# Degrees, root and Newton steps moved to the end of the third layer, masks moved between the projections

**Profile.** How to read it: one execution, slowest core, us unless ns; L and a number is a source line. 1 busy time by engine, 2 the same in 40 slices (tenths; PEclk the granted TensorE clock), 3 DMA queues, 4 the chain that set the end, 5 groups by cost and what they waited for, 6 DMA issues and landing times.

```text
span 2276.4 us, 26501 instructions
## 1 busy us (share of the span) xinstructions
PE 2134.1 (94%) x8424; PEld 1471.5 (65%) x8424; DVE 1898.3 (83%) x2815; ACT 1653.6 (73%) x2559; POOL 623.0 (27%) x217
## 2 busy tenths in 40 slices
PE   0699999999999999999999999999999999999997
PEld 0477666776577755776657766677656766577754
DVE  5788879988899888997889978988779988899754
ACT  3689775887758877697767977588775887756574
POOL 0002460015500264012720227102470015500264
PEclk9999999999999999999999999999999999999999
DMA  9234486445844367344764538544476445830101
GB/s 261 91 111 157 107 170 149 138 158 129 173 123 159 129 159 172 113 168 131 166 146 133 175 88 198 124 159 153 108 167 155 133 154 131 177 81 1 38 12 43
DMA packets 357722, 303.85 MB, mean 133 GB/s; under 512 B 25680, under 2 KB 316624, under 8 KB 357584
## 3 DMA queue, kind: packets, MB, share of 16 engines
q1 hardware_dynamic: 334608, 285.37, 46.4%
q10 hardware_dynamic: 22976, 16.79, 3.0%
HBM read 276.89 MB, written 25.17 MB: 133 GB/s over the span
## 4 chain that ended last, share of the span: by engine, by line
PE 73%; DVE 21%; DMA 2%; issue 2%; POOL 1%; ACT 1%; SPq 1%; DVEq 0%; POOLq 0%; ACTq 0%
PE ps_z L993 17%; PE ps_z L888 9%; PE ps_z L890 9%; PE ps_z L881 9%; PE ps_z L892 9%; DVE a_lo L684 8%; PE ps_e L977 5%; PE ps_e L979 4%; PE ps_e L981 4%; DVE ps_e L704 3%; DVE xs_lo L669 2%; PE ps_e L903 2%; DMA first<-in_adj_dram 2%; DVE feat L708 2%; DVE prob L815 2%
## 5 line engine op out<-in xcount | busy, mean ns | idle before, releaser
L684 DVE TENSOR_TENSOR a_lo<-adj_t,a_hi 128x1024 fp32r<-128x1024 f32 x624 | 749.7, 1224 | 79.0 <-ACT a_hi L481 78.2
L481 ACT ACTIVATE a_hi<-adj_t 128x1024 fp32r<-128x1024 f32 x560 | 579.2, 1052 | 179.3 <-PE ps_z L892 177.7
L1027 POOL TENSOR_TENSOR prob<-prob,adj_t 128x2048 f32<-128x2048 f32 (+1 forms) x128 | 479.0, 3742 | 257.5 <-ACT prob L591 257.5
L993 PE MATMUL ps_z<-prob,h_norm 128*128 128x512 f32 x1024 | 459.4, 592 | 11.6 <-issue 10.4
L888 PE MATMUL ps_z<-a_hi,xs_lo 128*128 128x512 f32 x1248 | 435.1, 430 | 27.7 <-DVE a_lo L684 18.4
L1016 POOL TENSOR_TENSOR feat<-feat,bias 128x512 f32<-128x512 f32 x32 | 98.4, 3075 | 1102.4 <-DVE xs_lo L669 1102.4
L890 PE MATMUL ps_z<-a_hi,xs_hi 128*128 128x512 f32 x1248 | 388.1, 392 | 0.0
L892 PE MATMUL ps_z<-a_lo,xs_hi 128*128 128x512 f32 x1248 | 385.7, 390 | 0.0
L993 PEld LDWEIGHTS ps_z<-prob,h_norm 128*128 128x128 f32 x1024 | 192.6, 189 | 215.3 <-issue 206.0
L888 PEld LDWEIGHTS ps_z<-a_hi,xs_lo 128*128 128x128 f32 x1248 | 222.5, 189 | 124.0 <-issue 75.3
L631 DVE STREAM_TRANSPOSE adj_t<-stage 128x1024 f32<-128x1024 f32 x224 | 268.8, 1226 | 19.1 <-POOL prob L1027 12.8
(11 more groups left out here) (88 smaller groups left out, 2147.3 us busy)
## 6 DMA issues: line engine op xcount, KB each, us to landing
deg_rows<-in_adj_dram SPq DMA_DIRECT2D x224, 512.0 KB, 4.3
stage<-in_adj_dram SPq DMA_DIRECT2D x896, 128.0 KB, 3.3
first<-in_adj_dram ACTq DMA_DIRECT2D x32, 256.0 KB, 13.1
first<-in_adj_dram SPq DMA_DIRECT2D x32, 256.0 KB, 14.9
x_dram<-feat SPq DMA_DIRECT2D x32, 256.0 KB, 2.4
feat<-in_x_dram SPq DMA_DIRECT2D x60, 128.0 KB, 3.7
h_dram<-h_rows SPq DMA_DIRECT2D x40, 192.0 KB, 2.1
h_in<-h_dram ACTq DMA_DIRECT2D x120, 64.0 KB, 3.2
```

The source lines that it names most:

```text
L481: nc.scalar.activation(a_hi[BUFFER[u]][:], half_columns(t, h), ACT.Copy).then_inc(s_hi_act, 1)
L684: nc.vector.tensor_tensor(a_lo[BUFFER[u]][:], half_columns(t, h), a_hi[BUFFER[u]][:].bitcast(F32), ALU.subtract).then_inc(s_lo, 1)
L993: last = nc.tensor.matmul(ps_z[g], h_norm[t % 2][:], natural(prob[t % RINGC][:], g), start=t == 0, stop=t == T - 1)
L1027: nc.gpsimd.tensor_tensor(r, r, adj_t[:, t, cols], ALU.mult).then_inc(s_prob, 1)
```

**Old kernel.**

- time, median of 3 runs: 2277.68 us (2277.22 to 2278.64)
- profiled execution: 2278.2 us, span 2276.4 us
- busy: PE 94%, DVE 83%, ACT 73%, POOL 27%
- granted TensorE clock: 0.998 of full speed
- PE waits at L977 (first matmuls of the scores) for DVE L815: 12.4 us in all, 8 times, longest 1.8 us
- second graph: Newton steps on DVE (L653 to L663): 521.86 to 525.08 us
- second graph: two table loads, root and warm-up on ACT (L452, L576): 516.19 to 519.22 us
- second graph: copies of `h_rows` and gates on ACT (L580, L581): 519.12 to 522.37 us
- second graph: PE at units 30 and 31 of the third layer, in the chain: from 501.36 and from 502.73 us
- second graph: first gather of the attention on PE (L993): starts at 529.35 us
- POOL multiply of tile 0 (L1027), second and last graph: 525.01 us for 2.38 us; 2162.99 us for 2.40 us
- last graph: two masks on DVE (L802): 2153.85 us for 3.98 us

**Reference program.**

```python
deg = jnp.sum(adj, axis=-1)
dinv = jnp.power(deg + EPS, -0.5)
adj_norm = dinv[:, :, None] * adj * dinv[:, None, :]
# three layers; the third has no relu
z = jnp.einsum('bij,bjf->bif', adj_norm, x)
z = jnp.einsum('bif,fo->bio', z, W) + b
h = act(z) + x
...
h = jnp.einsum('bnd,ed->bne', x, W_w) + W_b
e = jnp.einsum('bjl,bkl->bjk', h @ A, h)
e = e + jnp.swapaxes(e, 1, 2)
attention = jax.nn.softmax(jnp.where(adj > 0, e, NEG), axis=1) * adj
h_prime = jax.nn.relu(jnp.einsum('bij,bjk->bik', attention, h))
coeff = jnp.concatenate([x, h_prime], axis=-1) @ gate_w + gate_b
return coeff * x + (1.0 - coeff) * h_prime
```

**Change tried.** Three pieces of work get another place in the program of their engine. VectorE adds up the degrees of the next graph at unit 30 of the third layer (ahead of that unit's `a_lo`), no longer after the last epilogue. ScalarE takes the root and reloads the table of Exp after the last unit of the layer, ahead of the last two `move_z`, no longer at the start of attention; VectorE takes the five Newton steps after the second of the four last epilogues, no longer after the masking of tile 0. The masks of tiles 0 and 1 are made ahead of the first `ht_lo` and after the first `ut_lo`, no longer after the last `ut_lo`.

```diff
--- before.py
+++ after.py
@@ -125,6 +125,7 @@
 
 
 NEWTON = 5
+DEGREES_AT = 2 * UL + 30
 DINV_AT = 10
 ROWS_BEFORE = 2
 
@@ -525,6 +526,9 @@
                 while more and summed < SUMMED_BY.get(u, 0):
                     sum_rows(act, b, summed)
                     summed += 1
+            if more:
+                degree_root(act, b + 1)
+                nc.scalar.activation(warm[:], wb_col[:, 0:1], ACT.Exp)
             move_z(act, b, end, L - 1, 2)
             move_z(act, b, end, L - 1, 3)
 
@@ -570,10 +574,6 @@
                 if 0 < t and t + 2 < T:
                     load_h(t + 2)
 
-            if more:
-                degree_root(act, b + 1)
-
-                nc.scalar.activation(warm[:], wb_col[:, 0:1], ACT.Exp)
             for i, (t0, t1) in enumerate(GROUPS):
                 act.wait_ge(s_hr, NG * b + i + 1)
                 rows, gates = group(ps_z[i % G], t1 - t0)
@@ -741,6 +741,11 @@
             relu_gathered(dve, b)
             for i in range(NG):
                 end_group(dve, b, i)
+
+        def make_mask(dve, b, t):
+
+            dve.wait_ge(s_zw, CHUNKS * (b + 1) - 1 + t)
+            nc.vector.tensor_scalar(mask[t][:], adj_t[:, t], 0.0, None, ALU.is_le).then_inc(s_mask0, 1)
 
         def vector_layers(dve, b, end, more):
             for u in range(NU):
@@ -769,15 +774,20 @@
                         epilogue(dve, b, layer - 1, 2 + EPILOGUE_AT.index(since))
                     if 0 <= since - SPLIT_AT < T - TG:
                         split_x_lo(dve, b, layer, since - SPLIT_AT + TG)
+                if more and u == DEGREES_AT:
+                    degrees(dve, b)
                 if u + 1 < NU and HI_ON_DVE[u + 1]:
                     make_hi_dve(dve, b, end, u + 1)
                 if SPLIT_UNIT[u] and (layer == 0 or since >= 2):
                     make_lo(dve, b, u)
             for g in range(G):
                 epilogue(dve, b, L - 1, g)
-            if more:
-                degrees(dve, b)
+                if more and g == 1:
+                    for i in range(NEWTON):
+                        newton_step(dve, b + 1, i)
             for g in range(G):
+                if g == 0:
+                    make_mask(dve, b, 0)
                 dve.wait_ge(s_hthi, G * b + g + 1)
                 nc.vector.scalar_tensor_tensor(
                     out=natural(ht_lo[:], g), in0=by_quadrant(bank(g)), scalar=wb_col[:, 0:1],
@@ -788,6 +798,8 @@
                 nc.vector.scalar_tensor_tensor(out=tiles(ut_lo, g), in0=ps_z[g], scalar=wb_col[:, 1:2],
                                                in1=tiles(ut_hi, g).bitcast(F32), op0=ALU.add,
                                                op1=ALU.subtract).then_inc(s_utlo, 1)
+                if g == 0:
+                    make_mask(dve, b, 1)
 
         def vector_attention(dve, b, more):
             def inverse_total(t):
@@ -795,11 +807,6 @@
                 if t >= 2:
                     dve.wait_ge(s_hnorm, T * b + t - 1)
                 nc.vector.reciprocal(inv_total[t % 2][:], total[t % 2][:]).then_inc(s_inv, 1)
-
-            def make_mask(t):
-
-                dve.wait_ge(s_zw, CHUNKS * (b + 1) - 1 + t)
-                nc.vector.tensor_scalar(mask[t][:], adj_t[:, t], 0.0, None, ALU.is_le).then_inc(s_mask0, 1)
 
             def mask_scores(t, h):
 
@@ -831,8 +838,6 @@
 
 
             late = [t for t in range(T - 1) if not more or t < TG or t == T - 2]
-            make_mask(0)
-            make_mask(1)
             for t in range(T):
                 if t == 2:
                     for i in range(NG):
@@ -848,10 +853,6 @@
                 mask_scores(t, 1)
                 if t - 1 in late:
                     end_exp(t - 1)
-
-                if more and t == 0:
-                    for i in range(NEWTON):
-                        newton_step(dve, b + 1, i)
                 for v in TURNS.get(t, ()) if more else ():
                     if v not in TURNS_LATE:
                         turn_next(v)
```

**Outcome.** Change in run time: -0.39%.

The changed kernel takes 2269.61 us (median of 6 runs, 2268.68 to 2270.53) against 2278.89 us before (6 runs): 9.3 us less, a ratio of 0.9961 with a 95% interval of 0.9948 to 0.9974. The profiled execution took 2270.53 us, its span is 2268.7 us.

A forecast was written before the change was run, and what follows sets the result against it. The prediction took VectorE, then TensorE, to set the time at the start of attention. Savings of 6.7 us over seven graphs plus 1.2 us in the last, or 8 us, gave 2269.5 us, range 2264 to 2273.5.

The forecast's parts named there:

- What is added lies in idle time: End of third layer and projections: splits move 1.3 us, root and loads take 3.0 of 5.16 us, ht_lo slips 0.2-0.3 us.
- The Newton steps would "largely" fit: End of third layer: the five Newton steps fit largely into VectorE's 3.45 us of idle time.
- TensorE's 1.77 us would not all come back: Start of attention: tile 0's multiplies on VectorE and GpSimd still delay the first gather, 528.4 instead of 529.35 us.
- The meeting: Before the first gather: VectorE's multiply, ready at 526.2 us, meets GpSimd's, which runs until about 527.2 us.
- Seven times 0.95 and once 1.2 us: First gathers: 0.95 us saved in each of seven graphs, 1.2 us in the last; 6.7 + 1.2, or 8 us.
- Slower, if late row sums held up the splits: Unit 30: VectorE held 2 us beyond its 1.7 us slack costs 14 us, giving 2284 us; slower 0.04.

**Why the prediction was right, and where it missed.**

The main cause: before, VectorE held up TensorE between the projections and the first gather of every graph. It made two masks (2.35 us), masked tile 0, then took five small Newton steps (3.2 us) before it masked tile 1, and TensorE stood 1.77 us before the scores of tile 2. With both blocks moved into idle time that wait is 0.2 us, the stretch from the second batch of row matmuls to the first gather shrinks from 9.97 to 9.03 us in a usual graph, and the eight stretches together by 9.05 us in the profiled executions (7.67 us without a fall of TensorE's clock that lengthened one of them before). The time fell by 9.3 us, from 2278.89 to 2269.61 us (9.2 us in a second comparison).

- **The forecast of 2269.5 us, range 2264 to 2273.5 us.** Measured 2269.61 us. That they agree to 0.1 us is luck: the forecast took 8 us off 2277.68 us, while the comparison has 9.3 us between it and 2278.89 us. Of what the sum counts the traces show about 6.9 us: 7.67 us won in the stretches, 0.8 us given back after them. Of the other 2.4 us, 1.38 us are the fall of the clock in the profiled execution before; no run locates the rest.
- **What is added lies in idle time.** Right. The last two splits of the layer, which started at 497.02 and 499.00 us, now run back to back from 498.38 to 500.74 us, ahead of the units that need them (501.20 and 502.66 us in the timeline, where they stood at 501.11 and 502.57 us). The two table loads and the root end at 502.25 us, with 1.97 us still idle. The masks were to delay `ht_lo` by 0.2 to 0.3 us: the first starts 0.25 us later than before, the second 0.59 us, twice the forecast, and the third only 0.1 us, so idle time does take it up. TensorE runs 0.09 us later than before already at 498.13 us, ahead of the work that was added, and still 0.09 us later at 519.47 us.
- **The Newton steps would "largely" fit.** They fit with much to spare: 1.07 us in the new place, not 3.2. The price was read from rows beside GpSimd's bias additions of about 1.0 us each: the step at L659 took 0.94 us there and 0.18 us in the new place, where GpSimd is idle. It was off the path, so the sum did not suffer.
- **TensorE's 1.77 us would not all come back.** Right in mechanism and size for the usual graph: the first gather was put at 528.4 instead of 529.35 us, and starts at 528.49 us, with TensorE's work before it 0.09 us later, so 0.95 us saved. GpSimd's multiply ends at 527.15 us and VectorE's, ready at 526.32 us, ends at 528.2 us. With GpSimd's multiply of tile 0 cut to 32 columns (the rest left unmultiplied), VectorE's falls from 1.91 to 1.21 us, the gather comes 0.62 us sooner and the kernel takes 2264.08 us, 5.4 us less than the whole change. The meeting cost that much.
- **Seven times 0.95 and once 1.2 us.** Here sizes were off. The first graph saved 0.69 us, since its stretch had been 9.71 us; the last saved 1.34 us. The sixth saved 2.30 us in the profiled executions, because TensorE's granted clock had fallen there (below). Given back, and not foreseen: about 0.1 us between one graph's first gather and the next graph's rows, 0.8 us in all. No run isolates that.
- **Slower, if late row sums held up the splits.** It did not come: VectorE waits 2.57 us for the last sum, and TensorE's wait for the splits is 18.4 us in all before and after.

What the prediction did not say is how much the two blocks depend on each other. With the steps moved alone the kernel took 2280.5 us, 1.8 us more than before (1.0007, interval 0.9998 to 1.0016). With the masks moved alone it took 2271.97 us, 6.8 us less. The two make 5.0 us, the whole 9.2. What undoes the steps alone is GpSimd: the root and its table loads on ScalarE (3.0 us) held back the copies of `h_rows`, and so GpSimd's bias additions, until the masks were made (516.88 to 519.23 us); the row of the kernel before is

```profile
519.74 5.30 POOL L1022 TENSOR_TENSOR h_rows<-h_rows,bias 128x384 f32<-128x384 f32 x6 [34.47 <-ACT columns L581]
```

Moved away without the masks, they let the additions start at 516.0 us, together with the masks, which then took 3.98 instead of 2.35 us. With the steps moved alone and the bias added to 4 of 128 columns, the masks took 2.36 us and the kernel 2269.82 us, 9.15 us less than before: the masks can stay where they were, if GpSimd leaves them alone.

**What to carry to other kernels.**

Before moving work out of an engine's way, ask what it was holding back on the other engines: here two table loads on ScalarE kept GpSimd off VectorE's masks, and moving them alone gained nothing. Read the price of a short instruction from a place where its neighbour is as busy as it will be at the new place; 0.94 us became 0.18 us. A wait that ends does not return whole: look for the next engine whose result the waiting one needs, and follow that one's work to its end.

**What the runs showed of the hardware.**

**VectorE behind GpSimd.** An operation of VectorE that reads two SBUF tiles ended about 1.1 us after GpSimd's own, the length it has alone (1.21 us): GpSimd ended at 527.15 us and VectorE's multiply at 528.2 us in the changed kernel, 527.61 and 528.7 us with the steps moved alone. The masks, with one input in SBUF, took 2.02 us each beside the bias additions and 1.22 us without, and the additions were stretched as well, from 1.99 to 2.98 us for two. The masking of the scores, with one input in PSUM, took 1.2 to 1.3 us throughout. The Trainium skill, page "SBUF — State Buffer", section "SBUF: two separate sides", calls the ports that the two engines share an exclusive lock: of a GpSimd operation that reads SBUF and a VectorE operation that has two SBUF inputs or runs in a 2-port mode, the one that starts first has the ports for its whole instruction, and the other fully blocks. Section "Who interferes with whom" of the same page counts `tensor_scalar`, the operation of the masks, among those that can enter such a mode. The trace agrees: 1.91 us of multiply are 0.83 us until GpSimd's end at 527.15 us and 1.08 us after it. Two masks and two additions that met took 4.07 us together (515.98 to 520.05 us, with the steps moved alone), not far from 2.35 and 1.99 us one after the other.

**TensorE's clock after a short idle time.** In the profiled execution of the kernel before, the matmuls of the sixth graph ran at half speed for a while. These are busy times and the granted clock of TensorE by stretch (bounds, length, busy time and number of instructions of PE, PEclk, share of DMA, GB/s):

```profile
1612.00:1614.50 2.50, 2.50 (x13) 1.00 0.64 231
1614.50:1616.70 2.20, 0.42 (x3) 1.00 0.61 213
1616.70:1618.00 1.30, 1.30 (x5) 0.76 0.57 149
1618.00:1620.00 2.00, 2.00 (x6) 0.50 0.93 234
1620.00:1621.00 1.00, 1.00 (x4) 0.61 0.90 197
1621.00:1624.00 3.00, 3.00 (x9) 1.00 1.18 227
```

TensorE had stood 1.78 us before 1616.67 us, as in the other graphs, and resumed; then the clock went to 0.50, which is 1.2 instead of 2.4 GHz, and came back by 1621 us. The stretch to the first gather was 11.35 instead of 9.97 us, so the fall cost 1.38 us. The five other graphs with the same idle time show none, and neither does the changed kernel in its sixth graph (1.00 throughout 1600 to 1630 us), so what set the fall off is not shown. The timed runs list a mean granted clock each. Of the 26 runs of the kernel before beside the experiments, 10 were at 0.996 and took 2278.74 to 2281.81 us; the 16 others, at 0.997 or 0.998, took 2277.55 to 2279.38 us. All 39 runs of kernels with one or both blocks moved were at 0.998 or 0.999. So the kernel before loses more to the clock than these, and a part of the 9.3 us is that; how many falls a timed run had is not known.
